# The load of the context's key weights takes another place in SyncE's queue of a decoder layer

**Profiler page.** The page is one execution under the profiler, slowest core; times in us unless marked ns, Lnnn a source line. Parts: engine busy times, 40 slices in busy tenths (PEclk is TensorE's granted clock), DMA queues, the critical chain, the costliest instruction groups (busy, mean ns, idle before and its releaser), DMA issues.

```text
span 457.8 us, 5465 instructions; the slowest of 8 cores (451.1 to 457.8 us)
## 1 busy us (share of the span) xinstructions
PE 387.8 (85%) x1910; PEld 304.4 (66%) x1910; DVE 342.8 (75%) x590; ACT 257.3 (56%) x491; POOL 132.8 (29%) x154
## 2 busy tenths in 40 slices
PE   0489896999969757969999999959995879999996
PEld 0367675889959645748888888737774768754542
DVE  4699897998999984697856445587779885658673
ACT  1868967788633432854644266225259776537551
POOL 2162025040114453560000000044348573432110
PEclk9979998999988979779999999987999889999999
DMA  8772071605001550605176865522562232400001
GB/s 189 215 226 84 1 212 36 183 2 183 2 0 56 166 194 1 199 7 185 30 237 184 279 233 186 184 93 63 191 205 92 92 126 93 152 0 1 23 25 47
DMA packets 26731, 53.52 MB, mean 117 GB/s; under 512 B 1232, under 2 KB 1616, under 8 KB 26704
## 3 DMA queue, kind: packets, MB, share of 16 engines
q1 hardware_dynamic: 26704, 53.18, 36.7%
HBM read 52.12 MB, written 1.05 MB: 116 GB/s over the span
## 4 chain that ended last, share of the span: by engine, by line
PE 39%; DVE 20%; ACT 16%; issue 10%; DMA 8%; POOL 6%; SPq 0%; POOLq 0%; DVEq 0%; ACTq 0%
PE ps L1775 4%; DMA raw<-in_w_down 4%; PE ps L1902 3%; PE ps L1651 3%; PE ps L1646 3%; PE ps L1955 3%; PE ps L1647 3%; PE ps L1845 2%; PE ps L1820 2%; PE ps L1693 2%; ACT tm_mx L772 2%; PE ps L1779 2%; ACT tm_hT L765 2%; PE ps L1943 2%; ACT xa_E L975 2%
## 5 line engine op out<-in xcount | busy, mean ns | idle before, releaser
L1646 PE MATMUL ps<-tm_x_hi,w_hi 128*128 128x512 f32 (+2 forms) x192 | 66.5, 362 | 10.8 <-ACT tm_x_hi L792 6.4
L1647 PE MATMUL ps<-tm_x_hi,w_lo 128*128 128x512 f32 (+2 forms) x192 | 65.1, 354 | 0.0
L1105 DVE TENSOR_TENSOR w_lo<-raw,w_hi 128x2048 fp32r<-128x2048 f32 x17 | 40.0, 2353 | 22.6 <-ACT w_hi L736 22.6
L1646 PEld LDWEIGHTS ps<-tm_x_hi,w_hi 128*128 128x128 f32 x192 | 38.6, 201 | 18.3 <-issue 5.8
L1651 PE MATMUL ps<-tm_x_lo,w_hi 128*128 128x512 f32 (+2 forms) x192 | 44.5, 354 | 4.1 <-DVE tm_x_lo L1122 4.1
L736 ACT ACTIVATE w_hi<-raw 128x2048 fp32r<-128x2048 f32 x17 | 32.5, 1917 | 19.7 <-DMA raw<-in_w_value 10.7
L1647 PEld LDWEIGHTS ps<-tm_x_hi,w_lo 128*128 128x128 f32 x192 | 38.7, 202 | 4.2
L1651 PEld LDWEIGHTS ps<-tm_x_lo,w_hi 128*128 128x128 f32 x192 | 33.3, 199 | 9.8 <-DVE tm_x_lo L1122 4.6
L660 POOL TENSOR_TENSOR ln_sc<-ln_mv,eps 128x1 f32<-128x1 f32 (+1 forms) x6 | 2.1, 350 | 106.3 <-DVE ln_mv L1407 106.3
L817 ACT ACTIVATE raw<-raw 128x2048 f32<-128x2048 f32 x12 | 23.0, 1917 | 13.0 <-DMA raw<-in_w_down 12.9
L1775 PE MATMUL ps<-cm_x_hi,w_hi 128*128 128x512 f32 x64 | 26.6, 415 | 4.3 <-DVE cm_rl L1353 4.3
(11 more groups left out here) (251 smaller groups left out, 1054.5 us busy)
## 6 DMA issues: line engine op xcount, KB each, us to landing
raw<-in_w_gate SPq DMA_DIRECT2D x8, 1024.0 KB, 6.9
raw<-in_w_up SPq DMA_DIRECT2D x8, 1024.0 KB, 5.5
raw<-in_w_down SPq DMA_DIRECT2D x8, 1024.0 KB, 6.5
raw<-in_w_key SPq DMA_DIRECT2D x5, 1024.0 KB, 7.8
raw<-in_w_value SPq DMA_DIRECT2D x5, 1024.0 KB, 6.0
tm_xi<-in_x SPq DMA_DIRECT2D x2, 1024.0 KB, 13.3
raw<-in_w_recept SPq DMA_DIRECT2D x2, 1024.0 KB, 7.4
raw<-in_w_q SPq DMA_DIRECT2D x2, 1024.0 KB, 5.9
```

Source lines behind the costliest of these rows:

```text
L1105: v.tensor_tensor(w_lo[n % RING][:, :, :], raw[i % RAW][:, :, :], w_hi[n % RING][:, :, :].bitcast(F32), ALU.subtract).then_inc(lo_done, 1)
L1646: mm(out[:, 0:N[c]], w_hi[i][:, k, cols], xh[k], start=k == 0, stop=False)
L1647: mm(out[:, 0:N[c]], w_lo[i][:, k, cols], xh[k], start=False, stop=False)
```

**Starting point.**

| what | before |
|---|---|
| time, median of 3 runs | 462.45 us |
| profiled execution, span of the slowest core (core 5) | 457.8 us |
| spans of the cores | 451.1 to 457.8 us |
| TensorE busy (matmul) | 387.8 us, 85% |
| VectorE busy | 342.8 us, 75% |
| ScalarE busy | 257.3 us, 56% |
| GpSimd busy | 132.8 us, 29% |
| HBM read | 52.12 MB, 116 GB/s over the span |
| chain that ended last | PE 39%, DVE 20%, ACT 16%, issue 10%, DMA 8%, POOL 6% |

**Reference program.**

```python
# time mix
k = xk @ W_key;  v = xv @ W_value;  r = sigmoid(xr @ W_recept)
x = x + r * wkv_scan(k, v, w, u) @ W_out
# channel mix
h = rmsnorm(x, ln2_w);  sh = shift(h)
xk, xr = mixes of h and sh
x + sigmoid(xr @ W_recept2) * (square(relu(xk @ W_key2)) @ W_value2)
# cross attention, 16 heads of 64
q = x @ Wq;  k = context @ Wk;  v = context @ Wv
softmax(q k^T * SCALE) v @ Wo + bo
# feed-forward: weights rounded to -1, 0, 1 times their mean magnitude
scale = 1 / clip(mean(abs(w)), 1e-5);  wq = clip(round(w * scale), -1, 1) / scale
bitlinear(silu(bitlinear(x, w_gate)) * bitlinear(x, w_up), w_down)
```

**Change tried.** The loads up to the sixth magnitude panel stay where they were. Then comes the load of `ctx_k` with its wait, and only behind it the loads of `REC` and `KEY1`.

```diff
             early = raw_at[("w", KEY1)]
-            for i in range(6, early + 1):
+            last_mag = raw_at[("m", MAGS_TM - 1)]
+            for i in range(6, last_mag + 1):
                 load_raw(i)
 
             sp.wait_ge(*panel_used[CK - RING])
             sp.dma_start(ctx_k[:, :, :], t["w_k"].rearrange("(k p) n -> p k n", p=P)).then_inc(ck_in, 16)
+            for i in range(last_mag + 1, early + 1):
+                load_raw(i)
 
             sp.wait_ge(cm_T_done, KT)
```

**Estimate beforehand.** The prediction took one transfer, the context's key weights, to bound the kernel where the change acts, with TensorE standing still 5.51 us; 462.45 less 5.5 plus 0.3 gave 457.2 us, range 455.7 to 459.3.

**Outcome.** Run time went down by 1.4%.

With the change the kernel takes 456.48 us (median of 4 runs, 454.48 to 458.6) against 462.47 us before (4 runs); the ratio is 0.9855, 95% interval 0.9809 to 0.9902, so between 4.5 and 8.8 us less. The prediction was 457.2 us, range 455.7 to 459.3.

The account below looks back on a forecast made before the run.

Parts of the forecast that it names:

- The earlier issue and landing: SyncE's load of the context's key weights: issue moves from 156.12 to about 145.6 to 146, landing near 157.6 us.
- kept their issue: SyncE's receptance and second key panels: still issued near 153 to 156 us, as the magnitudes release them; users come later.
- the loads behind this point would move along: Later loads on SyncE: asked for by the transposes and weight splits behind this point, so they come earlier too.
- The length of the context product: First half of the context's key product on TensorE, 24 matmuls: would run from 162.3 to 167.0, formerly 4.73 us.
- Nothing new binds: Outputs behind the context product: low parts there at 167.8, first two row blocks fill until 169.8, so no new limit.
- The 0.3 us given back for shared transfers: Loads travelling together: 0.3 us allowed as a loss against the 5.5 us taken off.
- The sum of 5.2 us: Whole kernel: 5.5 us off for TensorE's pause, 0.3 given back, so 462.45 becomes 457.2 us.
- The clock as the way to slower: 48 receptance matmuls on TensorE: slow level costs 11.6 us, less 5.5, giving 468.6 us; chance of slower 0.03.

**Why the prediction was right, and which steps of it missed.**

**The main cause.** TensorE runs its instructions in order, and the first half of the context's key product stood ahead of the last output products of the time mix. The weights of that product, 1.5 MB, landed late, as SyncE sends its loads in order and this one stood behind two weight panels that wait for buffers: the receptance panel and the second key panel of the channel mix. So all of TensorE stood still for 5.87 us in the mean of eight cores, on the path that set the end, while the operands of the outputs came in. On the profiled core before, GpSimd had the first two of the four low parts (the small remainders of the split operands) of the second chunk ready at 164.61, and the product began at 167.81:

```profile
163.20 1.41 POOL L602 TENSOR_TENSOR tm_yB_lo<-tm_numB,tm_yB_hi 128x256 fp32r<-128x256 f32 x2
```

With the load ahead of the two panels the weights landed 4.1 us before the product began on the profiled core and 6.0 us before it in the mean, and the pause is gone. Two runs show that the gain comes from the late product ahead of the outputs and not from the new order of transfers by itself: with the loads as before and only that product moved behind the outputs, the kernel took 455.33 us (0.9886 of the time before); with the loads of the change and only a pause put back by a wait on TensorE, it took 461.45 us, 1.0046 of the time before.

**The earlier issue and landing: right, with a bound that did not hold.** The load was forecast to be issued at 145.6 to 146 and to land by 157.6, on the bound that it would need no more than its old 11.7 us. It was issued at 143.4 to 147.0 on the eight cores and took 9.4 to 12.9 us, 11.15 in the mean, so hardly less than before (11.75). On the profiled core it took 12.9 us, more than the bound, and was there at 158.1; the margin to the request at 162.1 covered that. The receptance panel and the second key panel kept their issue, 153.55 and 156.29 on that core. The step that the loads behind this point would move along held as well: from the load of the own rows, which SyncE sends after the last transposes ahead of the channel mix, to that of the third key panel it was 21.87 us before and 21.85 after.

**The length of the context product: missed.** The prediction carried its old length over, "from 162.3 to 167.0". It took 3.06 us in the mean instead of 4.90, so 1.84 us came off on top of the pause. On the profiled core before, the granted clock fell from 1.00 to 0.50 of full speed, from the level of 2.4 GHz to that of 1.2, while TensorE stood still (1.00 from 162 to 164 us, 0.50 from 165 to 171), and was 0.59 in the product behind the pause. Without the pause it stayed at 1.00 on the profiled core, and one matmul took 2.84 / 24 = 0.118 us instead of 4.73 / 24 = 0.197. The Trainium skill says the same (TensorE: Matmul & The Clock Gate, "What's actually happening"): the array's clock is set by how busy the engine has been of late. This case's trace agrees, 0.197 us behind a pause and 0.118 without. On cores 4 to 7 the product still took 3.1 to 3.4 us after the change, at a granted clock of 0.81 to 0.86 (161 to 166 us).

**"Nothing new binds": missed.** With the change the chain of waits goes through VectorE's reciprocals, residuals and statistics on six of the eight cores, and through the product and the outputs on the other two. On three cores, the profiled one among them, the product ends so early that the outputs wait for the low parts, 0.66 to 1.09 us; the mean over all eight is 0.35. The terms close: 5.87 + 1.84 = 7.71 us come off and 0.35 goes into the new waits, and from TensorE's last output of the first chunk to its last output of the second it took 16.26 us before and 9.01 after, 7.25 less. The stage from the last low part to the load of the own rows is 6.74 us shorter. With the product moved behind the outputs on top of the change, that stage took 10.34 us instead of 9.99: TensorE then waited 3.59 us in the mean for the low parts, and the outputs behind that wait ran slowly, on one core 6.81 us for 18 matmuls instead of 4.1.

**The 0.3 us given back for shared transfers: not seen.** The sixth magnitude panel, the last load ahead of the context's, landed after 6.8 us in the mean instead of 5.8. But with the product behind the outputs in both, the last low part of the second chunk was ready at 167.86 us with the early load and at 168.36 with the late one, so no delay is passed on.

**How much of the number is luck.** The sum of 5.2 us came near the measured 6.0 us (462.47 to 456.48) although two of its steps missed: the stage that it priced became 6.74 us shorter, not 5.2. In the profiled executions the mean span of the eight cores fell by only 4.2 us, as with the change the last low part was ready 1.0 us later and the stages behind the third key panel took 1.5 us more, part of it on cores 0 to 3 with their lower clock.

**The clock as the way to slower: did not come.** The fear was that the 48 receptance matmuls would run at the slow level and cost 11.6 us more. On the profiled core they took 11.83 us at a granted clock of 0.89, against 10.88 at 1.00 before; the first eight key matmuls behind the mix took 3.29 and the next eight 1.85, as the chain of waits after shows:

```profile
193.26 3.29 PE ps L1778 x8
...
197.83 1.85 PE ps L1778 x8
...
200.59 11.83 PE ps L1823 x48
```

**What stays open.** The stage is 6.74 us shorter, the time 4.5 to 8.8 us. Whether part of the stage's gain is given back later was not resolved, and neither was why cores 0 to 3 had the lower clock in all four executions of the change.

**What to carry to other kernels.**

A load that is issued in one queue with others is as late as the waits of all loads ahead of it: order the queue by when the data is first needed, and look at which of the loads ahead wait for a buffer. A filler on an in-order engine is only a filler if its data is there; if it may be late, it belongs behind the other work, which in this kernel gave nearly the same gain without touching a load. A filler whose data is there does more than fill: with the change it left TensorE at a granted clock of 1.00 on the profiled core, while with the product moved away TensorE waited 3.3 to 3.6 us in the mean, and on one core the outputs behind the wait ran at 0.50. Price a removed pause with the work behind it too, which may run faster, and then look for the engine that binds next.

**What the runs showed that was not expected.**

The place in the queue changed the transfer itself. Issued at about 155 us behind the two panels, the 1.5 MB took 11.75 us in the mean; issued at about 155 us ahead of them, 8.9 us. The receptance panel, which then went out 3.2 us later than before, took 11.3 to 14.0 us instead of 5.3 to 7.3. The transfers crowd each other: before, on the profiled core, the DMA engines were busy for 0.98 of the time from 155 to 162 us. The load that goes ahead gains and the ones behind it lose, and here that was not free for the panels: ScalarE waited 0.34 to 2.37 us for the receptance panel on seven of the eight cores. The Trainium skill has a sentence on this (DMA: Bandwidth & Descriptors, "Two DMAs through the same engine are not ordered"): within a queue of one DMA engine descriptors start in order, but are pipelined. This case agrees in that the three landed in the order of their issue, though overlapping.

How long a pause was did not by itself decide whether the product behind it was slow. With the load in the change's order but issued late, the product took 2.92 us on three cores, with pauses of 0.26, 1.37 and 3.23 us, and 4.21 to 4.54 us on the other five, with pauses of 2.62 to 4.33 us. So a pause of 3.23 us left it fast and one of 2.62 us did not.
